# Splitting the expert weights in pieces during the attention steps, and reordering the last attention step

## The chip, the cores and the metric

One core of one Trainium2 chip runs the kernel. The metric is the device time of one execution in microseconds (us), as a median over runs. TensorE (PE) multiplies matrices, VectorE (DVE), ScalarE (ACT) and GpSimd (POOL) work on tiles, and SyncE (SP) issues transfers. Each engine works through its own instructions in the order written; engines wait for one another by semaphores only.

## The reference

The input is `x`, 32 batches of 256 tokens of 128 features, in float32.

```
x = x + attention(layernorm(x))   # 16 heads of 64, causal; keys and values from a latent of 32
x = x + experts(layernorm(x))     # 8 experts: sum of gelu(x @ w1[e] + b1[e]) @ w2[e] + b2[e]
```

The sum over all experts is scaled by a factor of each token from a gate (logits, root mean square, softmax, maximum). `w1` is 8 x 128 x 256, `w2` is 8 x 256 x 128.

## The kernel before

**Layout.** The whole `x` (64 tiles of 128 tokens) stays on chip. Attention is worked off in 32 steps (`step(i, ...)` on each engine, i = 0 to 31, one batch each); then the experts in 16 chunks of 512 tokens (`chunk_step`). Products that need accuracy are done as three products of `fp32r` parts: a tile is split in a high part (ScalarE copies it to `fp32r`) and a low part (the tile less its high part).

**A step.** In step i TensorE does the second half of batch i's attention and the first half of batch i+1's, and the projections of batch i+2. With `t` counting four groups of heads it does: scores of batch i+1 (L935, L938), whose maxima VectorE takes (L637); `transpose_x` of batch i+2 (L895) after `rden_done`, which ScalarE copies to `xT_hi` and `xnT` (L462, L463) and GpSimd makes `xT_lo` of (L358), which `latents` (L908) waits for; transposed scores of batch i (`scores_T`, L948 and L950), whose exponentials ScalarE takes (L507), whose late keys GpSimd zeroes (`mask_probs`, L372) and partly adds in pairs (`sum_probs`, L381); the product with the latents (`weigh`, L964), which ScalarE copies to `O` (`copy_o`, L497). Near the end come `project(i - 1)` (L991), which VectorE adds to `X` (`residual`, L659), the transpose of the maxima (`transpose_max`, L998), and the sums of the exponentials (`sums`, L975 and L983). VectorE inverts these (`invert_sums`, L654), SyncE spreads the result over the partitions with 8 transfers (`spread_sums`, L285), and GpSimd multiplies `O` with it in the next step (`divide`, L389), which `project` needs. `batch_stats` (L588 to L595) takes the layernorm's statistics of batch i+5 and ends with step 26.

**The weights.** SyncE loads 8 pieces of 128 x 512 in the odd steps 1 to 15 (`load_w`). In step 30 ScalarE copies the high parts of all of `w1` and of all of `w2` (L532, L539); in step 31 VectorE makes their low parts (`low_weights`, L752), behind `gate_in(0)`. The parts lie in the buffers of the stacked queries, `Qs`. Chunk 0 waits for `w_lo_done`.

**The first chunk's preparation.** `chunk_stats(0)` (L664 to L672) is in step 29 on VectorE, between two groups of maxima, `normalize_chunk(0)` (L680) in step 30; in step 31 come `transpose_chunk` (L1006), `high_x` (L521), `low_x` (L686), `logits` (L1015, L1017), `gate_in` (L692 to L701). The gate needs GpSimd twice: a root (L397) and an exponential (L399), both in `gates(0)` after `divide(31)`; between them VectorE does `gate_max(0)` (L705 to L711), in chunk 0 ahead of `low_hidden(3)`.

**A chunk.** 16 blocks k of 128 hidden units each. TensorE does `up(k)` (L1026), ScalarE takes the gelu twice, as high part and in full (L569, L571), VectorE makes the low part (`low_hidden`, L729), TensorE does `down(k)` (L1033) two blocks later. `up` and `down` are three products of 512 columns, called a trio in this text. `project(31)` is behind block 7 of chunk 0.

The order of all this is written out by hand; no planner moves it.

Of the kernel before, what the change touches and what calls it, by code (L numbers as in the profile page):

```python
# [17 lines left out]
def preln_block(nc, x, Wq, Wkv, Wk_up, Wv_up, Wout, gate_w, gate_b, rms_w, w1, b1, w2, b2, out):  # L18
# [7 lines left out]
    P = 128  # L26
# [22 lines left out]
    with keep:  # L49
# [13 lines left out]
        w1_raw = sb("w1_raw", [P, E, FH])  # L63
        w2_raw = sb("w2_raw", [P, HC, D])
# [10 lines left out]
        xn = sb("xn", [P, QT, D], F32)  # L75
        xnT = sb("xnT", [P, L], F32)
# [67 lines left out]

        def query_banks(b, t):

            return SB_ if isinstance(b, int) and b == 0 and t % 2 else SA
# [42 lines left out]
        xn2 = sb("xn2", [P, CT, D], F32)  # L190
        yT = sb("yT", [P, CH], F32)
# [45 lines left out]
        with nc.Block() as block:  # L237
            @block.sync
            def _(sp):
# [16 lines left out]
                def load_w(n):  # L256

                    e, a = n % 4 * 2, n % 4 * 4
                    if n < 4:
                        sp.dma_start(w1_raw[:, e:e + 2, :], w1.rearrange("e d f -> d e f")[:, e:e + 2, :]).then_inc(ffn_in, 16)  # L260
                    else:
                        sp.dma_start(w2_raw[:, a:a + 4, :], w2.rearrange("e (a p) d -> p (e a) d", p=P)[:, a:a + 4, :]).then_inc(ffn_in, 16)
# [62 lines left out]
            def _(pool):  # L325
# [58 lines left out]
                def divide(b):  # L384
# [4 lines left out]
                    pool.tensor_tensor(On[:, :, :], O[:, :, :], rdb[:, :, :], ALU.mult).then_inc(on_done, 1)  # L389
# [5 lines left out]
                def gates(c):  # L395
                    pool.wait_ge(ms_done, c + 1)
                    pool.tensor_tensor(rms[:, :], ms[:, :], neg_half[:, 0:CT], ALU.pow).then_inc(rms_done, 1)  # L397
                    pool.wait_ge(z_done, c + 1)
# [19 lines left out]
                batches(pool, step)  # L418
                divide(B - 1)


                gates(0)
# [8 lines left out]
            def _(act):  # L431
# [787 lines left out]
```

## Time and profile before

| | us |
|---|---|
| three runs, median (lowest to highest) | 991.09 (989.77 to 991.25) |
| the profiled execution, and its span | 988.49, 986.8 |
| PE busy | 944.5 (96%) |
| DVE busy | 798.1 (81%) |
| ACT busy | 641.7 (65%) |
| POOL busy | 531.7 (54%) |

The attention steps fill the span up to about 592 us, the chunks the rest. The profile's map of 40 slices shows PE at nine tenths or more nearly everywhere; the slices at sevens and eights, at the start and around 545 to 615 us, are where it is not. Busy time says how long an engine had an instruction in work; where PE has gaps, the timeline names what ended each.

### The profile page before, as it was taken

The numbers are of one execution on the slowest core, as the hardware profiler recorded it, in microseconds if no ns is written. First come the engines' busy times: TensorE is split into PE (matmuls) and PEld (weight loads), VectorE is DVE, ScalarE is ACT, GpSimd is POOL, SyncE is SP. The second block draws the span as 40 slices with busy tenths as digits, with TensorE's granted clock in tenths as the row PEclk, the third lists the DMA queues.
The fourth block names the chain that finished last, engine by engine and source line by source line (L and its number), as shares of the span: only waits on it lengthen the run. The fifth ranks groups of instructions, "written<-read, shape, count | busy, mean of one in ns | idle before, by whom it ended". The sixth has DMA issues, their size and how long they took to land. (4 is left out here: it accounts for less than half of the span.)

```text
span 986.8 us, 26239 instructions
## 1 busy us (share of the span) xinstructions
PE 944.5 (96%) x8846; PEld 787.6 (80%) x8846; DVE 798.1 (81%) x3292; ACT 641.7 (65%) x989; POOL 531.7 (54%) x507
## 2 busy tenths in 40 slices
PE   7799999999999999999999877999999999999997
PEld 6678888888888888888888656888888888888886
DVE  4789999899999999998989844777777777777775
ACT  3255556454646555555556535888888888888886
POOL 2166868676777768686767664333333333333330
PEclk9699999999999999999999988999999999999999
DMA  4464645555565646454554200000000000000000
GB/s 127 115 159 122 171 119 154 133 152 139 139 154 132 154 121 162 107 145 123 122 135 121 74 24 22 12 12 12 11 11 11 11 11 11 11 11 11 11 12 22
DMA packets 80209, 81.43 MB, mean 83 GB/s; under 512 B 12165, under 2 KB 67493, under 8 KB 80101
## 3 DMA queue, kind: packets, MB, share of 16 engines
q1 hardware_dynamic: 71124, 63.23, 24.7%
q10 hardware_dynamic: 8976, 16.81, 7.2%
q8 instruction: 62, 1.02, 0.5%
q14 instruction: 47, 0.38, 0.1%
HBM read 7.64 MB, written 4.19 MB: 12 GB/s over the span
## 5 line engine op out<-in xcount | busy, mean ns | idle before, releaser
L637 DVE CUSTOM_DVE_ANT_0 scores_q<-scores_q,mask 128x128 f32<-128x128 f32 x1008 | 324.1, 394 | 17.0 <-PE scores_q L935 15.4
L729 DVE TENSOR_TENSOR Qstack<-probs,Qstack 128x512 fp32r<-128x512 f32 x256 | 176.9, 691 | 92.7 <-ACT probs L571 91.3
L1033 PE MATMUL bank<-Qstack 128*128 128x512 f32 x768 | 218.7, 393 | 5.9 <-DVE Qstack L729 5.8
L507 ACT ACTIVATE probs<-scores_k 128x1536 f32<-128x1536 f32 x126 | 183.0, 1452 | 63.0 <-PE scores_k L950 56.1
L372 POOL TENSOR_SCALAR_AFFINE_SELECT probs<-probs 128x512 f32<-128x512 f32 x256 | 159.7, 648 | 50.0 <-ACT probs L507 48.9
L1033 PEld LDWEIGHTS bank<-Qstack 128*128 128x128 f32 x768 | 143.6, 189 | 40.0 <-issue 8.3
L569 ACT ACTIVATE Qstack<-scores_q,b_col 128x512 fp32r<-128x512 f32 x192 | 132.5, 690 | 45.8 <-PE scores_q L1026 31.0
L497 ACT ACTIVATE O<-bank 128x256 f32<-128x256 f32 x128 | 45.8, 383 | 155.5 <-PE bank L964 90.6
L637 DVE DVE_READ_ACCUMULATOR2_ANT qmax<- 128x1 f32 x1024 | 143.4, 140 | 0.7
L571 ACT ACTIVATE probs<-scores_q,b_col 128x512 f32<-128x512 f32 x192 | 130.8, 681 | 0.0
L1026 PE MATMUL scores_q<-q_hi,Qstack 128*128 128x512 f32 x384 | 123.8, 404 | 0.0
L381 POOL TENSOR_TENSOR probs<-probs 128x512 f32<-128x512 f32 x96 | 121.5, 1279 | 2.7
L938 PE MATMUL scores_q<-Lstack,Qstack 96*128 96x256 f32 x504 | 106.0, 302 | 1.6 <-DVE qmax L637 0.3
L397 POOL TENSOR_TENSOR rms<-ms,neg_half 128x4 f32<-128x4 f32 x16 | 16.2, 1010 | 169.5 <-DVE ms L701 169.5
L964 PE MATMUL bank<-probs,latent 128*32 128x256 f32 (+1 forms) x2048 | 105.0, 335 | 0.3 <-ACT O L497 0.3
L399 POOL TENSOR_TENSOR ez<-euler,z 128x32 f32<-128x32 f32 x16 | 93.1, 5819 | 17.1 <-DVE z L711 17.1
L358 POOL TENSOR_TENSOR xT_lo<-xnT,xT_hi 128x256 fp32r<-128x256 f32 x32 | 23.4, 730 | 130.4 <-ACT xnT L463 130.4
L935 PEld LDWEIGHTS scores_q<-Lstack,Qstack 96*128 96x128 f32 x504 | 67.8, 194 | 27.9 <-issue 25.9
L938 PEld LDWEIGHTS scores_q<-Lstack,Qstack 96*128 96x128 f32 x504 | 79.9, 192 | 11.8 <-DVE qmax L637 6.2
L948 PE MATMUL scores_k<-Qstack,Lstack 98*128 98x512 f32 x252 | 83.8, 414 | 2.4 <-ACT probs L507 1.7
L964 PEld LDWEIGHTS bank<-probs,latent 128*32 128x32 f32 x2048 | 58.8, 111 | 33.0 <-issue 3.0
L389 POOL TENSOR_TENSOR On<-O,rdb 128x1024 f32<-128x1024 f32 x32 | 78.2, 2443 | 12.3 <-issue 11.3
(158 smaller groups left out, 1707.4 us busy)
## 6 DMA issues: line engine op xcount, KB each, us to landing
Qstack<-q_hi SPq DMA_DIRECT2D x248, 128.0 KB, 3.8
rdb<-rden SPq DMA_DIRECT2D x256, 64.0 KB, 2.0
Qstack<-q_lo ACTq DMA_DIRECT2D x120, 128.0 KB, 3.9
X<-in_L_attn_x_bld SPq DMA_DIRECT2D x16, 256.0 KB, 3.0
out<-probs SPq DMA_DIRECT2D x16, 256.0 KB, 2.3
w_raw<-in_L_ffn_w SPq DMA_DIRECT2D x8, 256.0 KB, 3.1
Qstack<-On SPq DMA_DIRECT2D x8, 128.0 KB, 2.3
probs<-in_L_attn_Wq SPq DMA_DIRECT2D x2, 256.0 KB, 4.2
```

Of the source, the lines that this page charges most:

```text
L372: ins = pool.affine_select(out=part, in_=part, compare_op=ALU.is_ge, fill=0.0, base=0, pattern=[[0, G], [1, P]], channel_multiplier=-1)
L381: pool.tensor_tensor(blocks[:, 3 * G:4 * G, :], blocks[:, 1:2 * G:2, :], blocks[:, 2 * G:3 * G, :], ALU.add).then_inc(summed, 1)
L399: pool.tensor_tensor(ez[:, :, :].rearrange("p j e -> p (j e)"), euler[:, :], z[:, :, :].rearrange("p j e -> p (j e)"), ALU.pow).then_inc(e ...
L507: act.activation(Pr[(NG * u + t) % PR][:, 0:PG], bank[:, :, :].rearrange("p a q -> p (a q)"), ACT.Exp).then_inc(exp_done, 1)
L569: act.activation(h_hi[k % NH][:, :], up_banks[k % RU], ACT.Gelu, bias=b1_col[:, k:k + 1]).then_inc(hhi_done, 1)
L571: act.activation(hid[k % NH][:, :], up_banks[k % RU], ACT.Gelu, bias=b1_col[:, k:k + 1]).then_inc(hid_done, 1)
L637: ins = dve.tensor_tensor_reduce(part, part, late, 1.0, MASKED, ALU.add, ALU.max, qmax[:, G * t + j, min(a_, 1):min(a_, 1) + 1])
L729: dve.tensor_tensor(h_lo[k % NH], hid[k % NH], h_hi[k % NH].bitcast(F32), ALU.subtract).then_inc(hlo_done, 1)
L938: ins = pe.matmul(bank[:, a_, j % 2 * L:j % 2 * L + L], Qs[u][0:KS, h, P:L], Ls[u][0:KS, :], start=True, stop=True)
L964: ins = pe.matmul(bank[C * j:C * j + C, q], Ln[u][:, s, :], p, start=(s == 0), stop=(s == 1), skip_group_check=True)
L1026: ins = pe.matmul(up_banks[k % RU], ws[:, k // 2, unit], xs[u], start=(m == 0), stop=(m == 2))
L1033: ins = pe.matmul(sum_banks[u][:, :], ws[:, k, :], hs[k % NH], start=(k == 0 and m == 0), stop=(k == HC - 1 and m == 2))
```

## The change

Eight weight pieces are now split one by one. `load_w` loads all of them into one buffer `w_raw` of 128 x 512, each after the last was used (`w_lo_done`). ScalarE copies the high part of a piece at the end of each odd step 1 to 15. GpSimd makes the low part at the start of each even step 2 to 16, ahead of `low_xT`. The parts have buffers of their own; `h_hi` and `h_lo` move to `Qs[2]`; `xn`, `xnT` and `xn2` share a buffer, and `yT` lies in `On`. The copies and subtractions of whole weights in steps 30 and 31 are gone.

`chunk_stats(0)` is parted: the statistics at the start of step 27, their aggregation at the start of step 28.

Step 31 has an order of its own on TensorE, ScalarE and GpSimd. `O` of batch 31 lies in `Pr[3]`. `sum_probs` is not done in it, and `sums` adds all three blocks of each group on TensorE (48 products in place of 36). `up(0)`, `up(1)` and `up(2)` of chunk 0 come in among its `weigh`. `gate_root(0)` stands ahead of `divide(30)` and `gate_exp(0)` ahead of `divide(31)`; `gate_max(0)` is at the end of VectorE's step 31. `project(30)` and its `residual` move into chunk 0 (blocks 5 and 6), `project(31)` to block 10 and its `residual` to block 12.

The diff, cut to its core and moved 8 columns to the left:

```diff
-w1_raw = sb("w1_raw", [P, E, FH])
-w2_raw = sb("w2_raw", [P, HC, D])
+w_raw = sb("w_raw", [P, 512])
...
+def O_of(b):
+    return Pr[3][:, 0:NG * L].rearrange("p (t q) -> p t q", q=L) if b == B - 1 else O
...
-w1_hi, w1_lo = [Qs[i][:, 0:E, :] for i in (2, 0)]
-w2_hi, w2_lo = [Qs[i][:, E:2 * E, :].rearrange("p a (b d) -> p (a b) d", b=2) for i in (2, 0)]
+WP = 8
+W1 = [sb("w1_hi", [P, E, FH], F32R), sb("w1_lo", [P, E, FH], F32R)]
+W2 = [sb("w2_hi", [P, HC, D], F32R), sb("w2_lo", [P, HC, D], F32R)]
+w1_hi, w1_lo, w2_hi, w2_lo = W1[0], W1[1], W2[0], W2[1]
+def weight_piece(n, part):
+    if n < WP // 2:
+        return W1[part][:, 2 * n:2 * n + 2, :].rearrange("p e f -> p (e f)")
+    return W2[part][:, 4 * n - 2 * WP:4 * n - 2 * WP + 4, :].rearrange("p a d -> p (a d)")
...
-h_hi = [columns(Qs[1], k) for k in range(NH)]
-h_lo = [columns(Qs[1], NH + k) for k in range(NH)]
+h_hi = [columns(Qs[2], k) for k in range(NH)]
+h_lo = [columns(Qs[2], NH + k) for k in range(NH)]
...
+            if n:
+                sp.wait_ge(w_lo_done, n)
+            if n < WP // 2:
+                sp.dma_start(w_raw[:, :].rearrange("p (e f) -> p e f", f=FH),
+                             w1.rearrange("e d f -> d e f")[:, 2 * n:2 * n + 2, :]).then_inc(ffn_in, 16)
...
             sp.wait_ge(rden_done, b + 1)
+            if b == B - 1:
+                sp.wait_ge(on_done, b)
...
-            pool.tensor_tensor(On[:, :, :], O[:, :, :], rdb[:, :, :], ALU.mult).then_inc(on_done, 1)
+            pool.tensor_tensor(On[:, :, :], O_of(b)[:, :, :], rdb[:, :, :], ALU.mult).then_inc(on_done, 1)
...
         def gates(c):
+            gate_root(c)
+            gate_exp(c)
+        def gate_root(c):
...
+        def low_weights(n):
+            pool.wait_ge(w_hi_done, n + 1)
+            pool.tensor_tensor(weight_piece(n, 1), w_raw[:, :], weight_piece(n, 0).bitcast(F32),
+                               ALU.subtract).then_inc(w_lo_done, 1)
         def step(i, r, u, ahead):
+            if i and i % 2 == 0 and i // 2 <= WP:
+                pool.wait_ge(rden_done, i)
+                low_weights(i // 2 - 1)
             if ahead == 1:
                 rsqrt_var(0, 0)
             if ahead >= 2:
                 low_xT(i + 2)
+            if not ahead:
+                for t in range(NG):
+                    mask_probs(i, t, u)
+                gate_root(0)
+                divide(i - 1)
+                return
             mask_probs(i, 0, u)
             sum_probs(i, 0, u)
...
         batches(pool, step)
+        gate_exp(0)
         divide(B - 1)
-        gates(0)
...
-            if later(b, 1):
+            if 1 <= b < B - 1:
                 act.wait_ge(on_done, b)
-            act.activation(O[:, t, :], banks[int(t != 1)][:, 0:L], ACT.Copy).then_inc(o_copied, 1)
...
         def step(i, r, u, ahead):
             if ahead >= 2:
                 copy_xT(i + 2)
-            exps(i, 0, u)
-            if ahead == 1:
-                act.wait_ge(ffn_in, 16 * 8)
-                act.activation(w1_hi, w1_raw[:, :, :], ACT.Copy).then_inc(w_hi_done, 1)
             if not ahead:
                 high_x(0, 0)
+                exps(i, 0, u)
+                exps(i, 1, u)
+                exps(i, 2, u)
+                copy_o(i, 0)
+                exps(i, 3, u)
+                act.activation(gelu_of_zero[:, :], zero_col[:, :], ACT.Gelu)
+                for t in range(1, NG):
+                    copy_o(i, t)
+                return
+            exps(i, 0, u)
             if ahead >= 2:
                 high_latents(i + 2, (u + 2) % NBUF)
             exps(i, 1, u)
             if ahead == 1:
-                act.activation(w2_hi, w2_raw[:, :, :], ACT.Copy).then_inc(w_hi_done, 1)
                 act.wait_ge(small_done, 1)
             if ahead >= 2:
                 high_queries(i + 2, turn(r, u, 1))
...
             copy_o(i, 2)
             copy_o(i, 3)
+            if i % 2 and i // 2 < WP:
+                act.wait_ge(ffn_in, 16 * (i // 2 + 1))
+                act.activation(weight_piece(i // 2, 0), w_raw[:, :], ACT.Copy).then_inc(w_hi_done, 1)
         batches(act, step)
...
-        def chunk_stats(c, u):
+        def chunk_stats(c):
...
+        def chunk_aggr(c, u):
...
-        def low_weights(k):
-            dve.wait_ge(w_hi_done, k + 1)
-            raw, high, low = ((w1_raw, w1_hi, w1_lo), (w2_raw, w2_hi, w2_lo))[k]
-            dve.tensor_tensor(low, raw[:, :, :], high.bitcast(F32), ALU.subtract).then_inc(w_lo_done, 1)
...
         def step(i, r, u, ahead):
             if i and AHEAD - 1 + i < B:
                 batch_stats(AHEAD - 1 + i)
+            if i == B - 5:
+                chunk_stats(0)
+            if i == B - 4:
+                chunk_aggr(0, 0)
             if later(i, 1):
                 invert_sums(i - 1)
             for t in range(NG):
...
-                if t == 2 and ahead == 2:
-                    chunk_stats(0, 0)
                 if t == 2 and ahead == 1:
                     normalize_chunk(0, 0)
                 if t == 1 and not ahead:
                     low_x(0, 0)
                     dve.wait_ge(small_done, 1)
                     gate_in(0)
-                    low_weights(0)
-                if t == 3 and not ahead:
-                    low_weights(1)
-            if later(i, 1):
+            if i and ahead:
                 residual(i - 1)
+            if not ahead:
+                gate_max(0)
             if ahead:
...
-                if k == 3 and not after(c, 1):
-                    gate_max(0)
-                if k == 7 and not after(c, 1):
+                if k == 6 and not after(c, 1):
+                    residual(B - 2)
+                if k == 12 and not after(c, 1):
                     residual(B - 1)
...
             for t in range(NG):
-                if t < NG - 1:
+                if t < NG - 1 and b < B - 1:
...
-                                            start=False, stop=(of(j) >= 2 * G), skip_group_check=True)
-                    ins.then_inc(d_ready, 1)
+                                            start=(t == 0 and of(j) < 2 * G and s == 0),
+                                            stop=(t == NG - 1 and of(j) >= 2 * G), skip_group_check=True)
+                    if t == NG - 1:
+                        ins.then_inc(d_ready, 1)
...
             r1, u1 = turn(r, u, 1)
+            if not ahead:
+                pe.wait_ge(rden_done, i)
+                transpose_chunk(0)
+                pe.wait_ge(m_stacked[u], 32 * (r + 1))
+                pe.wait_ge(exp_done, NG * i)
+                scores_T(i, 0, u)
+                scores_T(i, 1, u)
+                pe.wait_ge(small_done, 1)
+                logits(0, 0)
+                pe.wait_ge(exp_done, NG * i + 1)
+                scores_T(i, 2, u)
+                pe.wait_ge(o_copied, NG * i)
+                weigh(i, 0, u, banks[1])
+                pe.wait_ge(exp_done, NG * i + 2)
+                scores_T(i, 3, u)
+                pe.wait_ge(ms_done, 1)
+                weigh(i, 1, u, banks[0])
+                pe.wait_ge(w_lo_done, WP)
+                pe.wait_ge(exp_done, NG * i + 3)
+                up(0, 0, 0)
+                pe.wait_ge(o_copied, NG * i + 1)
+                weigh(i, 2, u, banks[1])
+                pe.wait_ge(exp_done, NG * i + 4)
+                up(0, 1, 0)
+                up(0, 2, 0)
+                pe.wait_ge(o_copied, NG * i + 3)
+                weigh(i, 3, u, banks[1])
+                sums(i, u, banks[0])
+                return
...
-                if not ahead and t:
-                    pe.wait_ge(exp_done, NG * i + t - 1)
-                elif t > 0 or later(i, 1):
+                if t > 0 or later(i, 1):
...
-                if t == 1 and not ahead:
-                    pe.wait_ge(small_done, 1)
-                    logits(0, 0)
...
-        pe.wait_ge(exp_done, NG * B)
...
-            if not after(c, 1):
-                pe.wait_ge(w_lo_done, 1)
             for k in range(HC):
-                up(c, k, u)
+                if k > 2 or after(c, 1):
+                    up(c, k, u)
...
                     elif k == LAG:
                         pe.wait_ge(o_copied, NG * B)
-                        pe.wait_ge(w_lo_done, 2)
                     down(c, k - LAG, u)
...
+                if k == 5 and not after(c, 1):
                     pe.wait_ge(rden_done, B)
+                    project(B - 2, banks[0])
+                if k == 10 and not after(c, 1):
+                    pe.wait_ge(x1_done, B - 1)
                     project(B - 1, banks[0])
```

## Rows read from the trace of the kernel before

**Rows 1.** Windows (start:end and length in us; busy us of each engine; PEclk; DMA): steps 28 to 31

```profile
515.77:532.66 16.89, 16.73 (x223) 14.19 (x219) 14.94 (x74) 9.37 (x14) 11.65 (x13) 1.00 0.50 127
532.66:552.50 19.84, 17.18 (x222) 14.18 (x218) 16.60 (x81) 9.36 (x14) 12.64 (x14) 1.00 0.45 110
552.50:572.80 20.30, 17.14 (x207) 13.68 (x203) 16.55 (x78) 10.91 (x11) 10.95 (x12) 0.92 0.11 29
572.80:592.40 19.60, 14.88 (x176) 10.75 (x176) 9.49 (x11) 8.69 (x11) 14.99 (x12) 0.83 0.10 28
```

**Rows 2.** Timeline (start us, length us, engine, line, operation; idle before it), seam of two plain steps

```profile
210.86 0.38 ACT L497 ACTIVATE O<-bank 128x256 f32<-128x256 f32 x1 [1.41 <-PE bank L964]
212.17 0.38 ACT L462 ACTIVATE xT_hi<-bank 128x256 fp32r<-128x256 f32 x1 [0.92 <-PE bank L895]
...
212.90 0.73 POOL L358 TENSOR_TENSOR xT_lo<-xnT,xT_hi 128x256 fp32r<-128x256 f32 x1 [3.56 <-ACT xnT L463]
...
214.03 0.28 PE L908 MATMUL bank<-xT_hi,wlat_hi 128*96 128x256 f32 x1
```

**Rows 3.** Timeline, nearest operations of the size of a weight piece

```profile
215.79 1.29 POOL L381 TENSOR_TENSOR probs<-probs 128x512 f32<-128x512 f32 x1
...
594.58 0.69 ACT L569 ACTIVATE Qstack<-scores_q,b_col 128x512 fp32r<-128x512 f32 x1
```

**Rows 4.** Timeline of step 29, VectorE and TensorE

```profile
543.21 0.87 DVE L664 BATCH_NORM_STATS2 st<-X 128x6 f32<-128x128 f32 x4
...
548.39 0.28 PE L998 MATMUL scores_q<-ident,qmax 128*32 128x128 f32 x1 [2.18 <-DVE qmax L637]
...
549.27 1.49 PE L975 MATMUL bank<-probs,one_t 128*32 128x128 f32 x48
```

**Rows 5.** Timeline of step 30: TensorE, ScalarE, VectorE

```profile
559.95 0.73 PE L948 MATMUL scores_k<-Qstack,Lstack 98*128 98x512 f32 x2 [1.50 <-ACT probs L507]
...
561.34 0.43 DVE L637 CUSTOM_DVE_ANT_0 scores_q<-scores_q,mask 128x256 f32<-128x256 f32 x1 [0.51 <-PE scores_q L938]
562.07 4.08 DVE L680 TENSOR_SCALAR xn<-X,mv,rstd 128x128 f32<-128x128 f32 x4
```

**Rows 6.** Timeline of step 31: TensorE, ScalarE, VectorE, GpSimd

```profile
577.04 0.25 PE L1015 MATMUL bank<-gw_parts,q_hi 128*128 128x16 f32 x1 [2.17 <-DVE q_lo L686]
...
584.85 3.38 PE L991 MATMUL bank<-Wvo,On 128*128 128x128 f32 x16 [2.09 <-ACT O L497]
...
576.06 1.46 ACT L507 ACTIVATE probs<-scores_q 128x1536 f32<-128x1536 f32 x1
...
586.16 1.28 ACT L553 ACT_TABLE_LOAD   x1
...
579.55 6.65 DVE L752 TENSOR_TENSOR Qstack<-w_raw,Qstack 128x2048 fp32r<-128x2048 f32 x2
...
575.85 1.23 POOL L372 TENSOR_SCALAR_AFFINE_SELECT probs<-probs 128x512 f32<-128x512 f32 x2 [7.19 <-ACT probs L507]
...
579.58 4.46 POOL L389 TENSOR_TENSOR On<-O,rdb 128x1024 f32<-128x1024 f32 x1
```

**Rows 7.** Timeline of chunk 0: TensorE, VectorE, GpSimd

```profile
595.57 0.93 PE L1033 MATMUL bank<-Qstack 128*128 128x512 f32 x3 [0.79 <-DVE Qstack L729]
...
604.44 1.62 PE L1033 MATMUL bank<-Qstack 128*128 128x512 f32 x3 [4.53 <-DVE Qstack L729]
...
610.17 1.95 PE L991 MATMUL bank<-Wvo,On 128*128 128x128 f32 x16
...
602.83 0.19 DVE L705 TENSOR_TENSOR lg<-lg,rms 128x32 f32<-128x32 f32 x1 [5.09 <-POOL rms L397]
...
605.72 1.29 DVE L729 TENSOR_TENSOR Qstack<-probs,Qstack 128x512 fp32r<-128x512 f32 x2
...
599.45 2.36 POOL L389 TENSOR_TENSOR On<-O,rdb 128x1024 f32<-128x1024 f32 x1 [8.53 <-issue]
...
603.77 5.81 POOL L399 TENSOR_TENSOR ez<-euler,z 128x32 f32<-128x32 f32 x1 [0.98 <-DVE z L711]
```

More of the change, by code:

```diff
@@ L74, in preln_block @@
         Pr = [sb(f"probs{i}", [P, PG + G * P], F32) for i in range(PR)]
-        xn = sb("xn", [P, QT, D], F32)
-        xnT = sb("xnT", [P, L], F32)
+        xx = sb("xx", [P, 2, L], F32)
+        xn, xnT = xx[:, 0, :].rearrange("p (s d) -> p s d", d=D), xx[:, 1, :]
         xT_hi = sb("xT_hi", [P, L], F32R)
@@ L189, in preln_block @@
         euler = sb("euler", [P, CT * E], F32)
-        xn2 = sb("xn2", [P, CT, D], F32)
-        yT = sb("yT", [P, CH], F32)
+        xn2 = xx[:, :, :].rearrange("p a (s d) -> p (a s) d", d=D)
+        yT = On[:, 0:2, :].rearrange("p a q -> p (a q)")
         lg = sb("lg", [P, CT, E], F32)
@@ L256, in load_w @@
                 def load_w(n):
-                    e, a = n % 4 * 2, n % 4 * 4
-                    if n < 4:
-                        sp.dma_start(w1_raw[:, e:e + 2, :], w1.rearrange("e d f -> d e f")[:, e:e + 2, :]).then_inc(ffn_in, 16)
-                    else:
-                        sp.dma_start(w2_raw[:, a:a + 4, :], w2.rearrange("e (a p) d -> p (e a) d", p=P)[:, a:a + 4, :]).then_inc(ffn_in, 16)
+                    if n:
[3 more added lines that the diff above has]
+                                     w1.rearrange("e d f -> d e f")[:, 2 * n:2 * n + 2, :]).then_inc(ffn_in, 16)
+                    else:
+                        a = 4 * n - 2 * WP
+                        sp.dma_start(w_raw[:, :].rearrange("p (a d) -> p a d", d=D),
+                                     w2.rearrange("e (a p) d -> p (e a) d", p=P)[:, a:a + 4, :]).then_inc(ffn_in, 16)
                 def load_small():
@@ L395, in gates, with gate_exp @@
                 def gates(c):
+                    gate_root(c)
+                    gate_exp(c)
+                def gate_root(c):
                     pool.wait_ge(ms_done, c + 1)
                     pool.tensor_tensor(rms[:, :], ms[:, :], neg_half[:, 0:CT], ALU.pow).then_inc(rms_done, 1)
+                def gate_exp(c):
                     pool.wait_ge(z_done, c + 1)
@@ L550, in step @@
                     exps(i, 3, u)
-                    if not ahead:
-                        act.activation(gelu_of_zero[:, :], zero_col[:, :], ACT.Gelu)
                     if ahead:
@@ L835, in chunk_step @@
                         if more and k == 4:
-                            chunk_stats(c + 1, 1 - u)
+                            chunk_stats(c + 1)
+                            chunk_aggr(c + 1, 1 - u)
                         if k == 6 and after(c, 1):
@@ L1107, in step @@
                                 transpose_x(i + 2)
-                            elif ahead:
+                            else:
                                 turn_small()
-                            else:
-                                transpose_chunk(0)
                             pe.wait_ge(m_stacked[u], 32 * (r + 1))
-                        if not ahead and t:
-                            pe.wait_ge(exp_done, NG * i + t - 1)
-                        elif t > 0 or later(i, 1):
+                        if t > 0 or later(i, 1):
                             pe.wait_ge(exp_done, NG * i + t)
@@ L1143, in step @@
                                 pe.wait_ge(q_lo_done, 2 * i + 6)
-                            elif ahead:
+                            else:
                                 pe.wait_ge(small_done, 1)
-                            else:
-                                pe.wait_ge(ms_done, 1)
                             weigh(i, 1, u, banks[0])
@@ L1183, in chunk_step @@
                             turn_y(c - 1)
-                        if k == 7 and not after(c, 1):
+                        if k == 5 and not after(c, 1):
                             pe.wait_ge(rden_done, B)
+                            project(B - 2, banks[0])
+                        if k == 10 and not after(c, 1):
+                            pe.wait_ge(x1_done, B - 1)
                             project(B - 1, banks[0])
```

1 line of the change is left out of this document (added).

## The prediction

> **What bounds the kernel now.** I read the map of slices first: PE is at nine tenths or more except around 545 to 615 us. So I cut that stretch by steps with the windows [rows 1]: step 28 takes 16.89 us with PE busy 16.73; steps 29, 30 and 31 take 19.84, 20.30 and 19.60 us, the last with PE busy 14.88 only and a granted clock of 0.83. Plain steps are bound by PE. The timeline of each late step then names what ended PE's gaps. In step 29 PE waits 2.18 us for maxima of VectorE, which had `chunk_stats(0)` between two groups [rows 4]. In step 30 VectorE is the bound: its only gap is 0.51 us, and `normalize_chunk` takes 4.08 us [rows 5]. In step 31 PE waits 2.17 us for `low_x` and 2.09 us for `O`, and VectorE's `low_weights` and GpSimd's `divide` stand in each other's way [rows 6]. In chunk 0 PE waits 0.79 us, then 4.53 us for `low_hidden(3)`, which is behind `gate_max(0)`, which is behind a root on GpSimd that is behind `divide(31)`, which started at 599.45, when the spread sums had landed [rows 7]. The chunks after that are at the pace of PE.
>
> **Weight pieces in steps 1 to 16.** Added: eight ScalarE copies and eight GpSimd subtractions of 128 x 512. Nearest rows: 0.69 us for a ScalarE operation of that size, 1.29 us for GpSimd [rows 3]. At the seam of two steps [rows 2] ScalarE's last `copy_o` ends at 211.24 and `copy_xT` starts at 212.17 after 0.92 us idle: the piece ends by 211.93 and fits, with 0.24 to spare. GpSimd has 3.56 us idle ahead of `low_xT` at 212.90, but its piece can't start before ScalarE's is done: 211.97 to 213.26. So `low_xT` (0.73) starts 0.36 late and ends at 213.99; PE's `latents` start at 214.03. That is just in time: 0 to 0.1 us per piece. I take 0.2 us in all. Bounds: nothing, and all of it exposed, 8 x (0.69 + 1.29) = 15.8. The new waits: SyncE's `load_w(n)` waits for `w_lo_done` in step 2n+1, and that fell due at the start of step 2n, so the `stack_q` transfers behind it are not held. GpSimd's wait for `rden_done` ends before ScalarE's piece does.
>
> **Step 29.** `chunk_stats` leaves. Without it step 29 is a plain step: 19.84 - 16.89 = 2.95. About 0.25 of that is another small delay that stays: +2.7 us gained. Bounds: 2.18 (the named wait) and 2.95. In steps 27 and 28 its parts (0.87 us for the statistics, less for the rest [rows 4]) take the place of `batch_stats`, which ends with step 26 and is about as long; nothing there.
>
> **Step 30.** ScalarE's two large copies go, and with them PE's wait of 1.50 us [rows 5]. But VectorE is the bound, so only its own gap is gained, 0.5 us. `normalize_chunk` stays at 4.08 us: GpSimd is as busy beside it as before. Bounds: 0 and 3 (if that overlap ends as well).
>
> **Step 31.** I lay the new order on the old clock, `rden_done(30)` at 572.8. Durations are those of the rows, with PE at full clock. `transpose_chunk` to 573.5; ScalarE now does `high_x` before any exponential, to 574.15; `low_x` to 574.9; by then PE has done `scores_T` 0 and 1, so `logits` start at 575.0 in place of 577.04, and the 2.17 wait is gone. `exps(0)` starts at 574.25 as before; then 1.45 us each: done at 575.7, 577.05 and 578.4. `mask_probs(0)` is ready at 577.1 (1.23 each [rows 6]), then 578.3 and 579.7. PE: `scores_T(2)` to 576.7, `weigh(0)` 577.1, `scores_T(3)` to 578.65, `weigh(1)` to 579.3, `up(0)` to 580.0, `weigh(2)` to 580.7, `up(1)`, `up(2)` to 582.1. ScalarE: `copy_o(0)` 578.7, `exps(3)` 580.05, the table load of 1.28 [rows 6] and the zero's gelu 581.5, `copy_o(2)` 582.15. So `weigh(3)` runs 582.2 to 582.9. `sums` are 96 records in place of 72, at 0.027 to 0.031 us each (48 in 1.49 [rows 4]): 2.7 us, +0.7, to 585.6. `invert_sums(31)` ends at 586.75. It stands before `low_hidden(0)` on VectorE, and `down(0)` is the next thing on PE: 586.75 + 0.69 + 0.1 = 587.55. That is a new wait of PE of 2.0 us. What is late next is thus the reciprocal, no longer the weights.
>
> **Chunk 0.** Before, `down(0)` starts at 595.57: 8.0 us later. From there to `project(31)` at 610.17 are 14.60 us [rows 7] for 11 trios of 0.69, 7.6 us: 7.0 lost, 4.53 as the wait and 2.5 at the low clock behind it. In the new kernel the root is done by 582.4, `gate_max` behind `divide(30)` (584.7) by 585.6, ahead of everything that needs it, so the 7.0 go. `project(30)` now runs here: -1.95. `divide(31)` needs sums spread at 586.75 + 6.5 = 593.3 (before: 592.9 to 599.45), so it ends at 595.7, six us before PE reaches block 10; the root for chunk 1 is done at 596.7, before VectorE reaches block 8. Sum: 8.0 + 7.0 - 1.95 = 13.05 us.
>
> **Contention and clock.** `low_weights` (2048 elements, twice) takes 6.65 us beside a `divide` of 4.46 that is 2.36 elsewhere [rows 6, 7]: first one ran, then the other, then the first again. The Trainium skill ("SBUF — State Buffer", SBUF: two separate sides) says that VectorE with two SBUF inputs and GpSimd exclude each other for a whole instruction; by this row that is so. The new `divide(31)` at 593.3 to 595.7 falls on `low_hidden(5)` and `(6)`, which a whole `divide` could hold up by at most 2.4 less 1.2 that two blocks of lag leave: 0 to 1.2, I take 0.3. PE's remaining gaps (2.0 at the end of step 31) may still cost clock: step 31's `project` took 3.38 where chunk 0's took 1.95 [rows 6, 7]. I take 0.9 for it, bounds 0 and 4.
>
> **Sum.** 2.7 + 0.5 + 13.05 - 0.2 - 0.3 - 0.9 = 14.85 us. The profiled execution took 988.49 (span 986.8), so one like it would take 973.6. The median of the runs is 991.09, 2.6 above; against it I forecast 976.2 us.
>
> **Rivals.**
> - *The clock stays low.* VectorE-bound step 30 and the 2.0 us gap leave PE at the lower of its two levels (1.2 of 2.4 GHz) through 8 us of the work now packed behind; at half speed that costs 4 us more: 980.2. For it: each long gap from 577 on was followed by slow products. Against: 2.18 us in step 29 was not (window 1.00 [rows 1]).
> - *GpSimd's exponential blocks VectorE.* `gate_exp(0)` (5.81 us [rows 7]) now falls on `low_hidden(0)` to `(2)`: from 585.6 to 591.4. If it shut VectorE out, `down(0)` would start at 592.2, 4.6 us later, less 0.3: 980.5. Against: beside the same operation two `low_hidden` took 1.29 us together [rows 7], undisturbed. By the skill's rule on the same page and section it would block the whole instruction; the trace disagrees for this one.
> - *The pieces are exposed in part*, because ScalarE or GpSimd reach the seam later than at 211: 0.7 us each, 5.6 us: 981.6.
> - *Slower than before.* The same place, with the consequence: `low_xT` late makes `latents` late, then VectorE's `low_latents`, which stands ahead of its maxima, on an engine busy 14.94 of 16.89 us [rows 1]. With 1.98 us of delay per piece and 0.3 more that VectorE can't catch up, 8 x 2.28 = 18.2 against 15.05 of gains: 994.2. It decides from 1.9 us per piece. Against: the 3.56 us of idle on GpSimd.
> - *The gains don't come*: another wait, say `normalize_chunk` or the spread sums, fills chunk 0 up to where it was. Only step 29 and some of step 31 remain, 4 us: 987.
>
> **How the numbers follow.** Forecast 0.67; low clock 0.12; exponential blocks 0.04; pieces in part 0.08; gains don't come 0.05; slower 0.04. 0.2% is 2 us, about what a measurement here can tell from no change. The forecast's own range, by the bounds of step 30 (+2.5), the clock (+0.9, -3) and step 29 (-0.5), is 973 to 979. The range 972.8 to 981.6 takes in the first three rivals, about 0.85 of the chance less tails. Faster 0.94, the same 0.02, slower 0.04.
>
> **What would show it.** Right: plain steps of 16.89 us also at 60 to 330 us, with `latents` not waiting for `xT_lo`; step 29 near 17.1 us; no wait of PE for `qmax` in it; step 31 at full clock but for a gap of 2 us ahead of the first `down`, ended by `low_hidden(0)`; no other gap of chunk 0 over 1 us. Wrong: a period of the even steps over 17.0; `rms` or `ez` ending a wait of PE; `low_hidden` of over 0.8 us; a granted clock of 0.8 or less through step 31 and chunk 0.

## The result and the profile after

The changed kernel takes 982.42 us (median of 4 runs, 982.06 to 982.51) where the kernel before takes 991.17 (4 runs beside them, 989.77 to 992.99): a ratio of 0.9916, interval 0.9896 to 0.9936. It is 8.7 us faster; forecast were 14.85, and 982.42 lies 0.8 above the range. The profiled execution took 982.06 us, its span is 980.3: 6.5 below the 986.8 of before.

The page after, engines first (busy time, share, instructions), then the map of slices:

```profile
PE 948.6 (97%) x8870; PEld 788.1 (80%) x8870; DVE 794.8 (81%) x3290; ACT 641.7 (65%) x995; POOL 533.0 (54%) x512
...
PE   7799999999999999999999989999999999999997
...
PEclk9599999999999999999999999999999999999999
```

The hole of PE at 545 to 615 us is closed but for one slice at eight tenths. To see where time went, I cut both spans at the same instructions: VectorE's `invert_sums` of a step, and the first `down` product.

| stage | before | after | difference | forecast |
|---|---|---|---|---|
| start to `invert_sums(0)` | 57.11 | 60.08 | +2.97 | 0 |
| steps 1 to 28 | 475.03 | 474.40 | -0.63 | +0.2 |
| step 29 | 19.35 | 17.14 | -2.21 | -2.7 |
| step 30 | 20.36 | 19.20 | -1.16 | -0.5 |
| then to the first `down` | 23.72 | 16.38 | -7.34 | -8.0 |
| first `down` to the end | 391.23 | 393.10 | +1.87 | -5.05 |

The forecast also had 1.2 for contention and clock, without a stage. The two rows with a plus are what went wrong. The windows of the kernel after, in the columns of [rows 1]: steps 28, 29, 30, 31, and the beginning of chunk 0:

```profile
515.77:532.66 16.89, 16.74 (x226) 14.18 (x222) 15.36 (x79) 9.36 (x14) 11.65 (x14) 1.00 0.54 135
534.48:551.62 17.14, 16.75 (x226) 14.19 (x222) 14.05 (x72) 9.36 (x14) 12.60 (x14) 1.00 0.50 127
551.62:570.82 19.20, 15.69 (x211) 12.66 (x207) 16.43 (x79) 7.12 (x8) 10.81 (x12) 1.00 0.11 31
570.82:587.20 16.38, 13.73 (x210) 9.48 (x202) 7.86 (x14) 12.72 (x18) 10.40 (x11) 1.00 0.12 34
587.20:612.00 24.80, 24.80 (x129) 20.79 (x130) 15.62 (x45) 16.97 (x28) 9.46 (x5) 1.00 0.08 22
```

Step 31 and chunk 0 run at a granted clock of 1.00 (the upper level, 2.4 GHz) where step 31 had 0.83 [rows 1], and chunk 0 has no gap of PE. What is left of waits is short: 2.24 us in step 30, and 1.72 ahead of the first `down`, as forecast (2.0).

```profile
567.71 0.28 PE L1039 MATMUL scores_q<-ident,qmax 128*32 128x128 f32 x1 [2.24 <-DVE qmax L677]
573.99 0.25 PE L1056 MATMUL bank<-gw_parts,q_hi 128*128 128x16 f32 x1
585.55 0.96 DVE L694 RECIPROCAL rden<-bank 128x128 f32<-128x128 f32 x1 [0.60 <-PE bank L1022]
586.42 1.82 DVE L771 TENSOR_TENSOR Qstack<-probs,Qstack 128x512 fp32r<-128x512 f32 x3
587.20 0.47 PE L1074 MATMUL bank<-Qstack,w_hi 128*128 128x512 f32 x1 [1.72 <-DVE Qstack L771]
```

**The start** is the same program in both. VectorE's first `invert_sums`, before and after, and the window of 20 to 60 us in each:

```profile
57.11 0.96 DVE L654 RECIPROCAL rden<-bank 128x128 f32<-128x128 f32 x1 [0.80 <-PE bank L983]
20.00:60.00 40.00, 30.30 (x270) 25.47 (x270) 29.83 (x161) 12.47 (x24) 11.23 (x15) 0.79 0.56 132
```

```profile
60.08 0.96 DVE L694 RECIPROCAL rden<-bank 128x128 f32<-128x128 f32 x1 [2.27 <-PE bank L1022]
20.00:60.00 40.00, 31.28 (x242) 26.68 (x246) 27.29 (x148) 11.14 (x19) 10.91 (x14) 0.66 0.55 130
```

A granted clock of 0.79 against 0.66. In the other profiled executions of this study this instruction stood anywhere from 57.7 to 60.4 us, at a clock of 0.62 to 1.00, whatever the kernel; stats_moved below, which up to here is the kernel before, has it at 59.88. The profiled execution of before was an early one; that is chance, not the change.

**The end** is not chance. One chunk of the kernel after takes longer. The transposes that begin two neighbouring chunks, before and then after:

```profile
709.64 0.60 PE L1006 MATMUL scores_k<-ident,xn 128*128 128x128 f32 x4
733.37 0.60 PE L1006 MATMUL scores_k<-ident,xn 128*128 128x128 f32 x4
```

```profile
818.90 0.60 PE L1047 MATMUL scores_k<-ident,xx 128*128 128x128 f32 x4
843.08 0.60 PE L1047 MATMUL scores_k<-ident,xx 128*128 128x128 f32 x4
```

Over 13 chunks the period is 23.726 us before and 24.173 after, so 15 chunks cost 6.7 us more, with no wait anywhere in them. PE has no gap from 640 to 940 us in either. The products themselves are longer. Groups of the stretch from 640 to 940 us (busy time, mean ns of one, idle before), before and after:

```profile
L1033 PE MATMUL bank<-Qstack 128*128 128x512 f32 x608 | 171.9, 391 | 0.0
```

```profile
L1074 PE MATMUL bank<-Qstack,w_hi 128*128 128x512 f32 x398 | 157.1, 395 | 0.0
```

The group before holds all the products of `down`, the one after those with high weights; shape and granted clock (1.00 from 640 to 940 us in both) are the same. Products overlap, so their length says less than their distance: from the start of one product of a `down` trio to the start of the next are 228.4 ns on average before and 233.3 after (mean of all such neighbours in the stretch), 2.1% more. What differs is where operands lie in SBUF: the weight parts, which lay in `Qs[2]` and `Qs[0]` (from byte 101504 and 68736 of each partition), now have buffers of their own at bytes 191936 to 224704, at the top of a memory filled up to 228192, and 64 bytes past a multiple of 128; and `h_hi`/`h_lo` moved. (The addresses in this text are sums of the buffers' sizes in the order of their allocation, the first buffer at 16512; the expectations give them roughly, in KB.)

### The profile page after: what moved, and what is told of

Same layout as the page of the kernel before. It is cut to its first block, busy times and chain, and to the rows that moved or that the text cites. A ratio compares the mean times of both kernels' runs of the same rounds, so it can differ in the third digit from the quotient of the medians.

```text
span 980.3 us, 26300 instructions
## 1 busy us (share of the span) xinstructions
PE 948.6 (97%) x8870; PEld 788.1 (80%) x8870; DVE 794.8 (81%) x3290; ACT 641.7 (65%) x995; POOL 533.0 (54%) x512
## 4 chain that ended last, share of the span: by engine, by line
PE 74%; DVE 17%; issue 5%; ACT 2%; DMA 1%; SPq 1%; POOL 0%; ACTq 0%; DVEq 0%; POOLq 0%
PE bank L1074 18%; PE scores_q L1067 14%; DVE scores_q L677 9%; PE bank L1003 6%; PE scores_k L1067 5%; PE scores_q L974 4%; PE bank L1014 4%; PE scores_q L977 4%; DVE qmax L677 4%; PE scores_k L987 3%; PE bank L956 3%; PE bank L1022 2%; DVE q_lo L661 2%; PE scores_k L989 2%; PE bank L1032 2%
## 5 line engine op out<-in xcount | busy, mean ns | idle before, releaser
L1074 PE MATMUL bank<-Qstack,w_hi 128*128 128x512 f32 x512 | 202.4, 395 | 2.3 <-DVE Qstack L771 2.2
L389 POOL TENSOR_SCALAR_AFFINE_SELECT probs<-probs 128x512 f32<-128x512 f32 x256 | 156.9, 637 | 46.8 <-ACT probs L542 45.3
L398 POOL TENSOR_TENSOR probs<-probs 128x512 f32<-128x512 f32 x93 | 117.6, 1278 | 2.6
L1074 PEld LDWEIGHTS bank<-Qstack,w_hi 128*128 128x128 f32 x512 | 96.0, 187 | 27.2 <-issue 2.6
L1074 PE MATMUL bank<-Qstack,w_lo 128*128 128x512 f32 x256 | 101.1, 395 | 0.0
L974 PE MATMUL scores_q<-Lstack,Qstack 96*128 96x128 f32 x504 | 79.4, 281 | 3.8 <-DVE qmax L677 1.3
L375 POOL TENSOR_TENSOR xT_lo<-xx,xT_hi 128x256 fp32r<-128x256 f32 x32 | 23.3, 727 | 106.1 <-ACT xx L498 106.1
```

What stands on the lines that cost most here:

```text
L389: ins = pool.affine_select(out=part, in_=part, compare_op=ALU.is_ge, fill=0.0, base=0, pattern=[[0, G], [1, P]], channel_multiplier=-1)
L398: pool.tensor_tensor(blocks[:, 3 * G:4 * G, :], blocks[:, 1:2 * G:2, :], blocks[:, 2 * G:3 * G, :], ALU.add).then_inc(summed, 1)
L974: ins = pe.matmul(bank[:, 0, j * P:j * P + P], Qs[u][0:KS, h, 0:P], Ls[u][0:KS, 0:P], start=True, stop=True)
L1074: ins = pe.matmul(sum_banks[u][:, :], ws[:, k, :], hs[k % NH], start=(k == 0 and m == 0), stop=(k == HC - 1 and m == 2))
```

## The experiments

Theory A: the order gains what was forecast, and the place of the weights costs 0.45 us per chunk. Rivals: B, the place of `h_hi`/`h_lo` (ScalarE and VectorE write them in `Qs[2]` while PE reads them); C, it is no matter of place: something in the new order costs the chunks their pace, or the gain of step 31 was never what it seemed. A "pace" below is the mean period of 13 chunks. Each median stands beside that of the kernel before on the same chip.

**stats_moved** (one part alone, on the kernel before)

```
+  if i == B - 5:
+      chunk_stats(0)
+  if i == B - 4:
+      chunk_aggr(0, 0)
...
-  if t == 2 and ahead == 2:
-      chunk_stats(0, 0)
```

> The kernel before with one edit: chunk_stats(0) parted over steps 27 and 28. If step 29's loss was VectorE's detour alone, the wait of 2.18 us for the maxima goes and the time falls by 2.4 to 2.9 us (to about 988.5). If something else makes step 29 long, nothing changes. Its chunks must still take 23.72 us each if the slower chunks of the changed kernel come from where its data lies, since no buffer moves here; near 24.17 if that pace is luck of an execution.

Measured: 987.81 us against 990.06, ratio 0.9976 (0.9956 to 0.9997). Step 29 takes 17.13 us, 2.2 less than before, pace 23.74. So this part alone is worth 2.3 us by the medians (the interval allows 0.3 to 4.4), just under the 2.4 to 2.9 expected.

**h_q1** (the kernel after, with `h` elsewhere)

```
-  h_hi = [columns(Qs[2], k) for k in range(NH)]
+  h_hi = [columns(Qs[1], k) for k in range(NH)]
...
```

> The changed kernel with the hidden parts h_hi and h_lo back in Qs[1]. Theory A (the place of the weight parts slows the chunks): a chunk still takes 24.17 us and the time stays within 1 us of the changed kernel. Theory B (the place of h slows them): a chunk takes 23.72 us, 15 x 0.45 = 6.7 us less, near 975.7.

Measured: 984.17 against 990.06, 0.9942 (0.9927 to 0.9957); pace 24.17. Theory B falls. The time is 1.75 us above 982.42, more than the 1 us expected; the kernel after itself took 984.17 when it was run again on this chip (changed_again).

**w_back** (h_q1, with the weights copied by ScalarE into `Qs` during chunk 0 and read there from chunk 1 on)

```
...
+  if k == 4 and not after(c, 1):
+      for to, of in ((v1_hi, w1_hi), (v1_lo, w1_lo), (v2_hi, w2_hi), (v2_lo, w2_lo)):
+          act.activation(to, of[:, :, :].bitcast(F32), ACT.Copy).then_inc(w_moved, 1)
...
```

> As h_q1, and from chunk 1 on the weights are read from copies in Qs[2] (high) and Qs[0] (low), where the kernel before has them; ScalarE makes the four copies of 128 x 2048 in chunk 0 (some 8 us, so the total says little; the chunks' period is what is read). Theory A: 23.72 us per chunk. Theory B or one in which the absolute addresses of all buffers matter (they are 14 KB lower than before): 24.17 us or another value.

Measured: 981.38 in one run, pace 23.71. No buffer moved between h_q1 and this one; only the address from which PE loads the same numbers changed, and the pace of before is back. This is the cleanest of the comparisons.

**w_low** (the buffers of the weights allocated ahead of `Qs`, bytes 54400 to 87168)

```
   w_raw = sb("w_raw", [P, 512])
+  W1 = [sb("w1_hi", [P, E, FH], F32R), sb("w1_lo", [P, E, FH], F32R)]
+  W2 = [sb("w2_hi", [P, HC, D], F32R), sb("w2_lo", [P, HC, D], F32R)]
```

> The changed kernel with the four weight buffers allocated ahead of the query stacks, 52 to 87 KB into a partition in place of 192 to 229 KB; all later buffers lie 32 KB higher. If the high end of the memory is slow to read for the weight load, a chunk takes 23.72 us and the time is near 975.7. If it is only a matter of separate buffers, 24.17 us and no change.

Measured: 977.32 against 990.06, 0.9881 (0.9856 to 0.9905); pace 23.729; first `down` to the end 386.56 us. It is 1.6 us above the 975.7 expected. Two neighbouring chunks:

```profile
815.33 0.60 PE L1047 MATMUL scores_k<-ident,xx 128*128 128x128 f32 x4
839.00 0.60 PE L1047 MATMUL scores_k<-ident,xx 128*128 128x128 f32 x4
```

In this kernel `x_hi` and `x_lo`, the moving operand of `up`, lie at bytes 193408 to 201600, and cost nothing. Theory C falls as well: the order is the same as in the kernel after, and with other addresses the pace and the gain are there.

**w_high_even** and **w_low_odd** (height and offset apart: 16 elements of padding shift the buffers by 64 bytes; high at 192000, a multiple of 128; low at 54464, 64 past one)

```
+  pad_a = sb("pad_a", [P, 16])
   W1 = ...
   W2 = ...
+  pad_b = sb("pad_b", [P, 16])
```

> The changed kernel with a pad of 64 bytes a partition ahead of the weight buffers (and one behind them), so that they start at a multiple of 128 bytes as the weights do in the kernel before and in w_low; they stay at 192 to 229 KB. Theory A1 (the high end of the memory is what is slow): a chunk still takes 24.17 us. Theory A2 (the start address off a multiple of 128 bytes is what is slow): 23.72 us.

> The counterpart: w_low with the same two pads, so that the weights lie at 52 to 87 KB and start 64 bytes past a multiple of 128. A1: a chunk takes 23.72 us. A2: 24.17 us. An effect between the two pairs would mean that both count.

Measured, one run each: high and even 981.79 us, pace 24.08; low and odd 978.43, pace 23.945. Neither of the two theories in the expectations holds alone, both count: height 0.35 a chunk, offset 0.22 when low and 0.09 when high.

**old_order** (the kernel before with the pieces in low buffers and `chunk_stats` moved, everything in step 31 and chunk 0 ordered as before)

```
-  act.activation(w1_hi, w1_raw[:, :, :], ACT.Copy).then_inc(w_hi_done, 1)   # step 30, w2_hi too
...
-  low_weights(0)                                                            # step 31, low_weights(1) too
...
+  if i % 2 and i // 2 < WP:
+      act.activation(weight_piece(i // 2, 0), w_raw[:, :], ACT.Copy).then_inc(w_hi_done, 1)
```

> The kernel before with only the weight pieces (in buffers at 52 to 87 KB) and the statistics in steps 27 and 28; step 31 and chunk 0 keep the order of before. My reading: the pieces take 2.1 us of VectorE and GpSimd standing in each other's way and 0.5 to 1 us of step 30 away, but GpSimd's root still stands behind divide(31), so the wait of 4.5 us in chunk 0 stays: 2.4 + 1 + 3.5 = 7 us under the kernel before, about 983, and 6 us over w_low. The rival: without whole weights the seam is free anyway and the order adds nothing; then it comes within 1.5 us of w_low (about 977.5).

Measured: 987.08 against 991.12, 0.9948 (0.9925 to 0.9971). With the copies gone both waits still stand, the one for `low_x` in step 31 and the one for `low_hidden(3)` in chunk 0, and between them the granted clock is 0.74:

```profile
577.53 0.25 PE L1029 MATMUL bank<-gw_parts,q_hi 128*128 128x16 f32 x1 [2.17 <-DVE q_lo L705]
603.95 0.77 PE L1047 MATMUL bank<-Qstack,w_hi 128*128 128x512 f32 x1 [4.54 <-DVE Qstack L748]
```

```profile
572.00:592.00 20.00, 16.94 (x205) 12.48 (x193) 5.73 (x9) 9.21 (x11) 10.86 (x12) 0.74 0.10 27
```

The expected 983 is missed: I had taken some of the gain to be the copies' own. Beyond the 2.3 of the statistics the pieces bring 1.7 us, which the noise of the two runs doesn't tell from nothing. Each set against the kernel before on its own chip, old_order is 4.0 us faster and w_low 12.7: the other 8.7 us by the medians, 6.6 by the ratios, belong to the order. The two profiled executions say where: from `invert_sums(30)` to the first `down` 22.74 us against 16.29, and from there to the end 391.1 against 386.6.

**old_order_gates** (old_order, with one line moved on GpSimd)

```
-  divide(B - 1)
   gates(0)
+  divide(B - 1)
```

> old_order with one move on GpSimd: the gate's root and exponential stand ahead of divide(31), not behind it; step 31 is otherwise in the order of before. My reading of chunk 0 (the root behind divide(31), behind the spread sums, holds up gate_max and with it low_hidden(3)): the wait of 4.5 us and the slow products behind it go, 5 to 7 us under old_order, near 981. The rival, that divide(31), now behind the exponential of 5.8 us, comes too late for project(31) behind block 7: the wait moves there and 1 to 3 us are gained.

Measured: 983.42 against 991.5, 0.992 (0.989 to 0.995). The wait of 4.54 is gone (0.21 left), but PE now waits for `divide(31)` ahead of `project(31)`, which is long besides, at a granted clock of 0.66 from 603 to 608 us:

```profile
603.44 3.65 PE L1003 MATMUL bank<-Wvo,On 128*128 128x128 f32 x16 [3.18 <-POOL On L400]
```

Against the kernel before it is 8.1 us faster, old_order 4.0: the move brings 3 to 4 us, less than the 5 to 7 expected, because the wait moved to `project(31)` as the rival of the expectation had it. So the place of the root is a part of what the order brings; that the rest needs the other moves, the later `project(31)` among them, is argued and not tried one by one.

**w_mid** and **lo_high** (where does "high" begin: all weights at 156544 to 189312; only the low parts high, the high parts low)

```
   # w_mid: W1, W2 allocated ahead of xx
   # lo_high:
+  w1h, w2h = sb("w1_hi", ...), sb("w2_hi", ...)      # at 54400
...
+  W1 = [w1h, sb("w1_lo", [P, E, FH], F32R)]          # at 208384
```

> The changed kernel with the weights at 157 to 189 KB (in units of 1000 bytes), multiples of 128 bytes, behind the probabilities and ahead of the normalized tokens; query stacks and hidden parts stay where the changed kernel has them. A1 with a border near the top (the weights were slow at 192 to 225 KB): a chunk takes 23.7 us. If the pace falls off gradually with the address, it is between 23.8 and 24.1. If the weights must lie ahead of the moving data, 24.1.

> The changed kernel with the high parts of the weights at 54 to 71 KB and the low parts at 208 to 225 KB, all at multiples of 128 bytes. One product of three then loads a weight from the high end. If the cost is one of each load from there, the excess of a chunk is a third of 0.38 us: 23.83 us. If it is one of switching between the ends, it is as large as with all weights high, 24.08, or larger. If the high end costs nothing by itself, 23.70.

Measured, one run each: w_mid 975.81 us, pace 23.727; lo_high 982.18, pace 23.993. A third of the loads high costs 0.27 of the 0.35 that all of them cost (23.83 us were expected for a third, 24.08 for a cost of switching), so the cost isn't a sum over loads. In lo_high the groups split by address, the products with high `w_lo` taking longer than those of `up` with low `w_hi`:

```profile
L1076 PE MATMUL bank<-Qstack,w_lo 128*128 128x512 f32 x201 | 79.7, 396 | 0.0
...
L1069 PE MATMUL scores_q<-q_lo,w_hi 128*128 128x512 f32 x151 | 59.0, 391 | 0.0
```

The distances from start to start (means, 620 to 950 us) show why a third costs most of it. In a `down` trio the two distances that begin or end with `w_lo` are 232.6 and 233.8 ns, where w_mid_again has 229.6 and 227.3. The third, from the last `w_hi` of `down` to the `w_hi` of the next `up`, is 228.2, as in w_mid_again (228.3); w_high_even has 232.1, 233.2 and 232.1. So a distance is long when either of its two products has a high weight, and that holds for two of three here.

**w_border** (weights at 182784 to 215552)

```
   # W1, W2 allocated ahead of wlat
```

> The weights at 183 to 216 KB: w1's high part and most of its low part below 196.6 KB, w2 above. If the slow end begins near 192 x 1024 bytes, up products load mostly from the fast part and down products from the slow one: a chunk takes 23.85 to 24.0 us. If it begins higher (208 KB), 23.7 to 23.8; if lower (at 190 KB), 24.0 to 24.1.

Measured: 983.58 us in one run, pace 24.08. The products of `up`, whose `w1_hi` begins at 182784, inside the range that was fast in w_mid, are slow too, in the same view as above:

```profile
L1074 PE MATMUL bank<-Qstack,w_hi 128*128 128x512 f32 x400 | 157.9, 395 | 0.0
...
L1067 PE MATMUL scores_k<-q_lo,w_hi 128*128 128x512 f32 x50 | 19.7, 395 | 0.0
```

This doesn't show that `w1_hi` itself is slow there. Every distance of an `up` trio has a neighbour in `w1_lo` (from 190976) or `w2_hi` (from 199168), and by lo_high one high neighbour is enough. A single border between 189312, where the weights of w_mid end, and about 191000 fits w_mid, w_border and lo_high together, and it is the case for which the expectation named 24.0 to 24.1; no run tests it further.

**changed_again** and **w_mid_again** (the kernel after, and w_mid, side by side)

> The changed kernel as it is, on one chip with the next two. Its chunks take 24.17 us again; its time is 6.5 to 7 us over w_mid_again if the place of the weights is all that lies between them (15 chunks x 0.45), whatever the start of an execution adds to either.

> The changed kernel with the weights below 190 KB: 23.7 us per chunk, near 976, 15 us under the kernel before. That is what I forecast for the change (976.2), so the step I missed would be this place alone. If it is nearer 979, part of the shortfall has another cause.

Measured: the kernel after 984.17 (6 runs, 980.78 to 985.77), 0.993 (0.9907 to 0.9953); w_mid_again 976.51 (4 runs, 974.54 to 978.47), 0.9861 (0.9834 to 0.9887), both against 990.26. They differ by two lines of allocation and 7.7 us, a little more than the 6.5 to 7 expected; 15 chunks of 0.45 are 6.7. A chunk of each:

```profile
916.94 0.60 PE L1047 MATMUL scores_k<-ident,xx 128*128 128x128 f32 x4
941.09 0.60 PE L1047 MATMUL scores_k<-ident,xx 128*128 128x128 f32 x4
```

```profile
815.30 0.60 PE L1047 MATMUL scores_k<-ident,xx 128*128 128x128 f32 x4
839.03 0.60 PE L1047 MATMUL scores_k<-ident,xx 128*128 128x128 f32 x4
```

**order_tight** and **tight_mid** (can the 1.7 us ahead of `down(0)` be had as well: a fourth `up` ahead of `sums`, and `invert_sums(31)` behind `low_hidden(1)`; with the weights as in w_low and as in w_mid)

```
...
+  up(0, 3, 0)                   # PE, ahead of sums
...
-  invert_sums(B - 1)            # VectorE
+  if k == 1 and not after(c, 1):
+      invert_sums(B - 1)
```

> w_low with up(3) of chunk 0 also ahead of the sums of batch 31, and invert_sums(31) on VectorE behind low_hidden(1) in place of ahead of low_hidden(0). My reading of the gap of 1.7 us ahead of the first down product is that low_hidden(0) stands behind the reciprocal: the gap goes and the time falls by 1.5 us against w_low. The rival: ScalarE's gelu pace (1.15 us a block) or the later divide(31) takes its place, and nothing is gained.

> order_tight with the weights placed as in w_mid. If its order gains what the gap ahead of the first down product held, it is 1 to 1.5 us under w_mid_again, near 974.8; if divide(31), which holds VectorE up for 1.4 us in block 7, takes it back, it is within 0.7 us of w_mid_again.

Measured: order_tight 976.87 against 991.12, 0.9848 (0.9815 to 0.988); tight_mid 978.95 against 990.26, 0.9875 (0.985 to 0.99), beside w_mid_again's 976.51. `down(0)` no longer waits, but `divide(31)` now meets `low_hidden`, and PE waits there. From order_tight:

```profile
588.01 0.50 PE L1075 MATMUL bank<-Qstack,w_hi 128*128 128x512 f32 x1
596.73 2.44 POOL L406 TENSOR_TENSOR On<-probs,rdb 128x1024 f32<-128x1024 f32 x1 [4.33 <-DMA rdb<-rden]
597.60 2.12 DVE L771 TENSOR_TENSOR Qstack<-probs,Qstack 128x512 fp32r<-128x512 f32 x1 [0.69 <-ACT probs L611]
599.86 0.47 PE L1075 MATMUL bank<-Qstack,w_hi 128*128 128x512 f32 x1 [0.88 <-DVE Qstack L771]
```

The gap has moved, not gone, and in tight_mid there are two of them (0.88 and 0.99 us) with a granted clock of 0.91 in 592 to 612 us. The 1 to 1.5 us expected didn't come: nothing is gained that could be told from none. w_low, w_mid_again and order_tight, 12.7 to 14.3 us under the kernel before, can't be told apart; on the same chip w_mid_again is 7.7 under the kernel after, and w_low 6.9.

## Why the prediction was off, step by step

- **Step that failed.** "The chunks after that are at the pace of PE" was taken as: their time doesn't change. The pace of PE itself changed. The diff gives the weights buffers of their own, and the prediction priced only who writes them and when, never where they lie. That term was nought and measures +6.7 us. With the weights low or in the middle, the same program takes 976.51 us (w_mid_again) and 977.32 (w_low) where 976.2 was forecast.
- **Pieces** (0.2, up to 15.8 if exposed): free as far as the traces can tell. Steps 1 to 28 take 475.03 and 474.65 us in the two without pieces (before, stats_moved), 474.2 to 476.6 in the fifteen with them, so the 0.63 us less of the kernel after is chance. The seam is as laid out: GpSimd's piece ends at 215.55, `low_xT` starts 0.6 us after `xT_hi` is there and ends at 216.24, and `latents` (216.75) don't wait for it:

```profile
213.50 0.62 ACT L597 ACTIVATE w_hi<-w_raw 128x512 fp32r<-128x512 f32 x1
214.53 0.38 ACT L497 ACTIVATE xT_hi<-bank 128x256 fp32r<-128x256 f32 x1 [0.41 <-PE bank L934]
...
214.27 1.28 POOL L427 TENSOR_TENSOR w_lo<-w_raw,w_hi 128x512 fp32r<-128x512 f32 x1 [2.10 <-ACT w_hi L597]
215.50 0.74 POOL L375 TENSOR_TENSOR xT_lo<-xx,xT_hi 128x256 fp32r<-128x256 f32 x1
...
216.75 0.28 PE L947 MATMUL bank<-xT_hi,wlat_hi 128*96 128x256 f32 x1
```

- **Step 29** (2.7, bounds 2.18 and 2.95): 2.21 in this pair of executions, 2.3 by medians in stats_moved. Right in kind, a little high.
- **Step 30** (0.5): 1.16. Its length varies from one execution to the next: 19.20 us in the kernel after, w_low and w_back, 19.84 in w_high_even (granted clock 0.83), 20.98 in h_q1 (0.76), so the last 0.7 can't be given to the change.
- **Step 31** (8.0 at the first `down`): 7.34, and the wait of 2.0 for the reciprocal measures 1.72. `logits` start without a wait at 573.99. `sums` are 96 records in 2.80 us (2.7 forecast), all of them behind the last `weigh`:

```profile
582.68 2.80 PE L1022 MATMUL bank<-probs,one_t 128*32 128x128 f32 x96
```

- **First `down` to the end** (391.23 - 5.05 = 386.2): 386.56 in w_low. So 7.0 and 1.95 were right, once the weights lie as before. old_order shows the other side: without the order all 4.5 us of the wait stay.
- **Contention and clock** (0.3 and 0.9): `divide(31)` falls at 594.29 and takes 2.40, and one `low_hidden` has 1.08 in place of 0.61; PE doesn't wait for it. By the rule of the Trainium skill ("SBUF — State Buffer", SBUF: two separate sides) a whole `divide` would hold VectorE. Both traces agree: here the subtraction starts 0.54 us ahead of `divide`'s end and ends 0.54 behind it, and in order_tight the one of 2.12 us ends 0.55 behind it. It costs little here only because it meets the end of `divide`:

```profile
594.29 2.40 POOL L406 TENSOR_TENSOR On<-probs,rdb 128x1024 f32<-128x1024 f32 x1 [3.84 <-PE bank L1032]
...
596.15 1.08 DVE L771 TENSOR_TENSOR Qstack<-probs,Qstack 128x512 fp32r<-128x512 f32 x1 [1.58 <-ACT probs L611]
```

- **Exponential blocks VectorE** (rival, 980.5): it fell. `gate_exp(0)` takes 5.43 us from 585.02, and the three `low_hidden` in it (586.42, 1.82 together) are undisturbed. Over the whole kernel 48 `low_hidden` lie inside the 16 exponentials, and none takes over 0.70 us:

```profile
585.02 5.43 POOL L422 TENSOR_TENSOR ez<-euler,z 128x32 f32<-128x32 f32 x1 [0.81 <-DVE z L753]
```

- **Low clock** (rival, 980.2): it gives nearly the measured time and is still wrong. The clock is 1.00 in both windows from 570.82 to 612.00. A part of it does exist in other executions of this order, whatever the place of the weights: from `invert_sums(30)` to the first `down` w_mid, w_border and lo_high have 0.90 or 0.91 and 17.8 to 18.2 us, the kernel after 1.00 and 16.38.
- **The base.** The sum was made against one execution, and corrected to the median by 2.6 us; stage by stage this very execution was early at the start (57.11 us to the first `invert_sums`, against 57.7 to 60.4 in others). Pairs of executions differ by 3 us there, and only medians compare. One slip in the working: the bounds named (3 us of clock, 0.5 of step 29) put the upper end of the forecast's own range at 979.7, not 979; the measured time is above that as well.

Not settled: what in the high place slows the products, and where exactly it begins. The fill of the memory is not it: w_back and w_low are as full as the kernel after.

## What to carry over

When an edit gives data a buffer of its own, ask also at which address it comes to lie: PE's pace in a dense stage changed by 2% here with no wait in any view, and a stage that the diff doesn't touch must be measured as well, by its period. An order that closes a stall may leave the clock high behind it: in chunk 0 that was worth 2.5 us beside a stall of 4.5. And a gap that was closed by putting work ahead of it came back where the displaced work met another engine's large operation.

## What the runs showed of the hardware

- Stationary operands (128 x 128 weights) at bytes 192000 to 224768 of a partition made the chunks 1.5% slower (24.08 against 23.727 us; w_high_even, w_mid); from 54400, 68736 and 156544 they did not. A start 64 bytes past a multiple of 128 cost 0.9% in the low place (23.945 against 23.729; w_low_odd, w_low) and 0.4% in the high one (24.173 against 24.08). Both together are the 1.9% of the kernel after: 233.3 against 228.4 ns from product to product within a `down` trio. A moving operand at 193408 to 201600 cost nothing (w_low, w_mid).
- With only the low parts high, the distance between two products was long when either had its weight there (232.6 and 233.8 ns), and as in the fast kernels when neither had (228.2; lo_high).
- GpSimd's power of 128 x 32 (5.43 us) ran beside VectorE's subtractions without disturbing them (48 of them, none over 0.70 us), while its product of 128 x 1024 (2.4 us) stopped them; a small VectorE product beside `divide(30)` took 2.36 us:

```profile
581.85 2.37 POOL L406 TENSOR_TENSOR On<-O,rdb 128x1024 f32<-128x1024 f32 x1
...
581.91 2.36 DVE L747 TENSOR_TENSOR lg<-lg,rms 128x32 f32<-128x32 f32 x1 [5.02 <-POOL rms L418]
```

- The granted clock in 20 to 60 us was 0.62 to 1.00 over executions of the same instructions. The eleven at 0.62 or 0.66 reached the first `invert_sums` at 59.4 to 60.4 us, the six at 0.70 to 1.00 at 57.1 to 59.3.
